# Reordering the passage into eight graph steps, with the first normalisation in three groups

## The diff under test

The lists are reordered up to the steps. On TensorE, `neigh2` comes ahead of most small products (`sv`, `q.0`, `pw2`); normalisation, transposes, coefficients and copies go block by block, in the groups (0, 1), (2), (3); the high products of the first step come in two halves (`hia` for blocks 0 and 1, `hib` for 2 and 3). Softmax inputs are split (`nv`) after the last `sv`, and `soft.0` moves behind `g.1.1`. Blocks 2 and 3 of the adjacency are converted by VectorE in place of one block; the test for low parts is one product and a maximum, with its register load in a stage of its own. In the tail, x is added by TensorE (`base`: an identity times the high and low parts of x), where `awake` products stood; the last statistics and normalisation read PSUM, the vector stage `scatter` is gone, the groups are (0, 1), (2, 3), and ScalarE issues one of the three stores.

```diff
@@ -31,28 +31,30 @@
 
 
 ORDER = {
-    "tensor": """awake.0.16 loop.0 z.0 bt.0 bt.1 awake.6.3 bt.2 z.1 bt.3 loop.1 n1hi.0 rrow chk n1hi.1 n1mid n1low v n1lo.0
-        n1lo.1 pw0 pair2.0 sv.6 pw1 pair2.1 sv.5 q.0 neigh2 sv.4 pw2 q.1 sv.3 q.2 awake.1.2 t1.0 sv.2 sv.1 g.0.0
-        t1.1 sv.0 g.0.1 hi.7 soft.0 g.1.0 lo.7 g.1.1 hi.6 lo.6 q.3 hi.5 soft.1 g.2.0 lo.5 g.2.1 hi.4 edges lo.4 q.4
-        turn hi.3 g.3.0 lo.3 g.3.1 hi.2 lo.2 weights hi.1 g.4.0 lo.1 g.4.1 picked hi.0 lo.0 awake.2.15 t2.0 l2.0
-        t2.1 l2.1 l2.2 l2.3 awake.3.16 score0 gather0 awake.4.2 gather qv.0 score qv.1 awake.4.6 spread turnsum
-        awake.3.3 share awake.5.1 wout awake.5.2 scatter""",
-    "scalar": """w1 xt.0 bh.0 bh.1 z.0 xt.1 bh.2 bt.0 bt.1 bt.2 rdiag bt.3 z.1 w2 mean rrow lowt v vc.1 sig h1.0.0 h1.0.1 pw0
-        h1.1.0 vc.2 sv.6 h1.1.1 pw1 vc.3 triple sv.5 z2 q.0 nv vc.4 sv.4 vc.5 vc.6 vc.7 vc.8 q.1 sv.3 rstd.0.0
-        norm.0.0 q.2 t1.0 sv.2 rstd.0.1 norm.0.1 sv.1 t1.1 sv.0 init soft.0 g.7 even.0 g.6 q.3 rowsum.0 g.5 soft.1
-        edges g.4 even.1 q.4 rowsum.1 g.3 rowsum.2 rowsum.3 w_qv g.2 weights g.1 picked rstd.1.0 norm.1.0 t2.0
-        rstd.1.1 norm.1.1 l2.0 t2.1 l2.1 l2.2 l2.3 rstd.2.0 norm.2.0.0 split3.0 norm.2.0.1 split3.1 rstd.2.1
-        split3.2 rstd.2.2 split3.3 gather.0 qv.0 gather.1 qv.1 exp expand wout rstd.3.0 norm.3.0 rstd.3.1 rstd.3.2""",
-    "vector": """r.0 r.1 same.0 r.2 z.0 r.3 bh.3 same.1 same.2 z.1 same.3 own.0 chk own.1 h1.0.0 h1.0.1 hlo.0.0 h1.1.0
-        hlo.0.1 h1.1.1 hlo.1.0 hlo.1.1 alpha order z2 neigh2.0 stats.0.0 chain.0.0 neigh2.1 norm.0.0 stats.0.1
-        chain.0.1 t1.0 norm.0.1 t1.1 rank.0 init t.7 soft.0 g.7 t.6 recip.0 g.6 t.5 rank.1 soft.1 g.5 t.4 recip.1
-        g.4 t.3 turn g.3 t.2 g.2 t.1 picked weights g.1 login t.0 last.0 stats.1.0 chain.1.0 last.1 norm.1.0
-        stats.1.1 chain.1.1 t2.0 norm.1.1 l2.0 t2.1 l2s.0 l2.1 l2t.0 l2s.1 l2t.1 stats.2.0 chain.2.0 l2.2 shift.2.0
-        l2s.2 l2.3 l2t.2 l2s.3 stats.2.1 l2t.3 chain.2.1 stats.2.2 chain.2.2 norm.2.1 split3.1 norm.2.2 split3.2
-        split3.3 gather.0 leaky gather.1 seg part.0 shares expand part.1 mix wout scatter.0 stats.3.0 chain.3.0
-        scatter.1 shift.3.0 stats.3.1 stats.3.2 chain.3.1 chain.3.2 norm.3.1 norm.3.2""",
+    "tensor": """awake.0.16 loop.0 z.0 bt.0 awake.6.6 bt.1 awake.6.3 z.1 bt.2 loop.1 bt.3 n1hi.0 n1hi.1 chk rrow n1mid haslow
+        n1low n1lo.0 n1lo.1 v pair2.0 pw0 pair2.1 neigh2 pw1 q.0 sv.6 pw2 sv.5 t1.0 t1.1 q.1 sv.4 g0.0 g0.1 sv.3 hia
+        t1.2 t1.3 g0.2 sv.2 q.2 g0.3 hib sv.1 g.1.0 sv.0 lo.7 g.1.1 soft.0 hi.6 lo.6 q.3 hi.5 soft.1 g.2.0 lo.5
+        g.2.1 hi.4 edges lo.4 q.4 turn hi.3 g.3.0 lo.3 g.3.1 hi.2 lo.2 weights hi.1 g.4.0 lo.1 g.4.1 picked hi.0
+        lo.0 awake.2.15 t2.0 l2.0 t2.1 l2.1 l2.2 l2.3 awake.3.16 score0 gather0 awake.4.2 gather qv.0 score qv.1
+        awake.4.6 spread turnsum awake.3.3 share base.0 base.1 wout base.2 base.3 awake.5.1 scatter""",
+    "scalar": """w1 xt.0 bh.0 xt.1 bh.1 z.0 bt.0 bt.1 bt.2 bt.3 z.1 rdiag w2 mean rrow lowt triple v vc.1 sig h1.0.0 h1.0.1
+        h1.1.0 h1.1.1 pw0 z2 pw1 vc.2 q.0 rstd.0.0 sv.6 vc.3 vc.4 norm.0.0 sv.5 t1.0 t1.1 vc.5 q.1 vc.6 vc.7 vc.8
+        sv.4 rstd.0.1 init.0 norm.0.1 rstd.0.2 init.1 norm.0.2 sv.3 t1.2 t1.3 init.2 sv.2 q.2 init.3 sv.1 sv.0 nv
+        g.7 soft.0 even.0 g.6 q.3 rowsum.0 g.5 soft.1 edges g.4 even.1 q.4 rowsum.1 g.3 rowsum.2 rowsum.3 w_qv g.2
+        weights g.1 picked rstd.1.0 norm.1.0 t2.0 rstd.1.1 norm.1.1 l2.0 t2.1 l2.1 l2.2 l2.3 rstd.2.0 norm.2.0.0
+        split3.0 norm.2.0.1 split3.1 rstd.2.1 split3.2 rstd.2.2 split3.3 gather.0 qv.0 gather.1 qv.1 exp expand wout
+        rstd.3.0 norm.3.0 rstd.3.1 norm.3.1 store""",
+    "vector": """r.0 same.0 r.1 r.2 bh.2 r.3 bh.3 same.1 same.2 same.3 z.0 chk z.1 own.0 own.1 h1.0.0 h1.0.1 hlo.0.0 h1.1.0
+        hlo.0.1 h1.1.1 hlo.1.0 hlo.1.1 alpha order z2 conv.0 conv.1 y0.0 y0.1 stats.0.0 chain.0.0 conv.2 y0.2
+        norm.0.0 conv.3 y0.3 stats.0.1 chain.0.1 t1.0 t1.1 stats.0.2 chain.0.2 norm.0.1 norm.0.2 t1.2 init.0 t1.3
+        init.1 init.2 init.3 rank.0 t.7 g.7 soft.0 t.6 recip.0 g.6 t.5 rank.1 soft.1 g.5 t.4 recip.1 g.4 t.3 turn
+        g.3 t.2 g.2 t.1 picked weights g.1 login t.0 last.0 stats.1.0 chain.1.0 last.1 norm.1.0 stats.1.1 chain.1.1
+        t2.0 norm.1.1 l2.0 t2.1 l2s.0 l2.1 l2t.0 l2s.1 l2t.1 stats.2.0 chain.2.0 l2.2 shift.2.0 l2s.2 l2.3 l2t.2
+        l2s.3 stats.2.1 l2t.3 chain.2.1 stats.2.2 chain.2.2 norm.2.1 split3.1 norm.2.2 split3.2 split3.3 gather.0
+        leaky gather.1 seg part.0 shares expand part.1 mix wout stats.3.0 chain.3.0 stats.3.1 shift.3.0 chain.3.1
+        norm.3.0 shift.3.1 norm.3.1""",
     "gpsimd": """const const2 nodes w1 xt.0 const3 xt.1 wd fc w2 negn q.0 q.1 q.2 nv apad g.7 g.6 q.3 g.5 l2sum g.4 q.4 rows
-        g.3 onehot.0 g.2 onehot.1 g.1 weights onehot.2 onehot.3 split3.0 s1""",
+        g.3 onehot.0 g.2 onehot.1 g.1 weights onehot.2 onehot.3 s1 split3.0""",
 }
...
@@ -279,19 +292,19 @@
         PAIR2_BANK = (2, 3, 6, 7)
         Q_BANK = (5, 4, 7, 3, 3)
 
-        SV_BANK = (0, 0, 0, 6, 6, 4, 4)
+        SV_BANK = (2, 2, 2, 6, 6, 6, 6)
         L2_BANK = (4, 0, 4, 0), (6, 7, 2, 6)
 
 
-        SCALAR_CHUNKS = {(0, 0): (2, 3), (0, 1): (6, 7), (1, 0): (2, 3), (1, 1): (6, 7), (2, 0): (0, 1, 2, 3), (2, 1): (),
-                         (2, 2): (), (3, 0): (0, 1, 2, 3), (3, 1): (), (3, 2): ()}
-
-        GROUPS = (((0, 1), (2, 3)),) * 2 + (((0, 1), (2,), (3,)),) * 2
+        SCALAR_CHUNKS = {(0, 0): (1, 3), (0, 1): (5,), (0, 2): (7,), (1, 0): (2, 3), (1, 1): (6, 7), (2, 0): (0, 1, 2, 3), (2, 1): (),
+                         (2, 2): (), (3, 0): (0, 1), (3, 1): (4, 5)}
+
+        GROUPS = ((0, 1), (2,), (3,)), ((0, 1), (2, 3)), ((0, 1), (2,), (3,)), ((0, 1), (2, 3))
 
         VECTOR_LOW = 2
 
         AWAKE = ((0, "ones", 0), (2, "loop2", NB - 1), (4, "t.0", NB - 1), (3, "t2_lo.1", 1), (1, "l2_s.3", 0),
-                 (1, "shares", 0), (0, "bt.0", 0), (0, "conv2.1", 1))
+                 (4, "mix", 1), (0, "bt.0", 0), (4, "loop2", NB - 1))
         QV_BANK = (6, 4)
         SCATTER_BANK = (0, 1, 6, 7)
...
@@ -318,7 +331,7 @@
             engine.wait_ge(loaded[what], 16)
 
         def b_hi_done(engine, a):
-            if a == NB - 1:
+            if a >= 2:
                 engine.wait_ge(dve_done, dve[f"b_hi.{a}", 0])
             else:
...
@@ -347,12 +360,12 @@
             for what in ("xT0", "adj0", "adj1", "adj2", "xT1", "adj3", "w", "w2", "x", "nv", "ends", "l2", "l3"):
                 dst, src = loads[what]
                 sync.dma_start(dst, src).then_inc(loaded[what], 16)
-            for blocks in GROUPS[3]:
-                for a in blocks:
-                    normalized(sync, 3, a)
-                part = slice(blocks[0], blocks[-1] + 1)
-                sync.dma_start(out[:, part], X[:, part]).then_inc(y_stored, 16)
-            sync.wait_ge(y_stored, 16 * len(GROUPS[3]))
+            for a in (0, 1):
+                normalized(sync, 3, a)
+            sync.dma_start(out[:, 0:2], X[:, 0:2]).then_inc(y_stored, 16)
+            normalized(sync, 3, 3)
+            sync.dma_start(out[:, 3:4], X[:, 3:4]).then_inc(y_stored, 16)
+            sync.wait_ge(y_stored, 16 * 3)
 
         @block.gpsimd
...
@@ -639,17 +653,15 @@
                     copy(z2H[:, a], ps[:, PAIR2_BANK[a], :].rearrange("p (b w d) -> p b w d", b=GB, w=2)[:, :, 0, :],
                          scale=r[:, a:a + 1]).then_inc(act_done, 1)
 
-            def t1(h):
-
-                for j in range(2):
-                    ac.wait_ge(pe_done, pe[f"t1.{h}", j])
-                    copy(TH[:, :, block_of(2 * h + j)], turned(j), bias=1.0).then_inc(act_done, 1)
-
-            def init():
-                for a in range(NB):
-                    ac.wait_ge(pe_done, pe[f"g.0.{a // 2}", a % 2])
-                    copy(gH[0][:, a], two_q(a)[:, 0]).then_inc(act_done, 1)
-                    copy(g[0][:, a], two_q(a)[:, 0]).then_inc(act_done, 1)
+            def t1(a):
+
+                ac.wait_ge(pe_done, pe[f"t1.{a}", 0])
+                copy(TH[:, :, block_of(a)], turned(a % 2), bias=1.0).then_inc(act_done, 1)
+
+            def init(a):
+                ac.wait_ge(pe_done, pe[f"g0.{a}", 0])
+                copy(gH[0][:, a], two_q(a)[:, 0]).then_inc(act_done, 1)
+                copy(g[0][:, a], two_q(a)[:, 0]).then_inc(act_done, 1)
 
             def g_high(s):
...
@@ -692,15 +704,19 @@
                 A.activation(rstds[:, mine], logs[:, mine], ACT.Exp, scale=-0.5).then_inc(act_done, 1)
 
             def norm(i, h, block=None):
-                src = X if i == 0 else F
                 ac.wait_ge(dve_done, dve[f"shift.{i}.{h}", 0])
                 for c in SCALAR_CHUNKS[i, h]:
                     a, b = c // GB, c % GB
                     if block not in (None, a):
                         continue
-                    ins = A.activation(X[:, a, b, :], src[:, a, b, :], ACT.Identity, bias=shift[:, c:c + 1],
```

(190 more changed lines are left out.)

40 lines of the change are left out of this document (23 added, 17 removed).

## What the kernel has to compute

```python
# x: (16, 512, 128), adj: (512, 512); layer norm over the last axis after each layer
x = LN(x + L0(x))   # h = relu(h@w_loop + adj @ (h@w_neigh) + b), twice, on x; then (x + h)/2
x = LN(x + L1(x))   # h = x@fc_in.T + b; w_eff = w*clip(d,0,1) @ w.T; alph = sigmoid(alpha); dt = 1/8
                    # 8 times: h += dt*(alph*0.5*(adj@h - h) + h@w_eff - h + x)
x = LN(x + L2(x))   # concat of x, x*rowsum(adj), its squares, and the same with
                    # softmax(relu(nv1 @ nv2)), then @ W + b
x = LN(x + L3(x))   # attention over 256 edges, 4 heads: leaky scores, a softmax per source node,
                    # weighted sum of values, @ W_out.T
```

## Where the time went without the edit

| | before |
|---|---|
| median of 3 executions | 136.66 us (135.69 to 174.35) |
| profiled execution's own time | 137.02 us |
| its span, slowest core | 135.2 us (cores 132.7 to 135.2) |
| TensorE (PE) busy | 118.0 us, 87% |
| VectorE (DVE) busy | 99.3 us, 73% |
| ScalarE (ACT) busy | 69.1 us, 51% |
| GpSimd (POOL) busy | 56.5 us, 42% |
| chain that ended last | PE 70%, ACT 10%, DVE 9%, DMA 5%, issue 4% |

### One profiled run, no edit

The page is one execution under the profiler, slowest core; times in us unless marked ns, Lnnn a source line. Parts: engine busy times, 40 slices in busy tenths (PEclk is TensorE's granted clock), DMA queues, the critical chain, the costliest instruction groups (busy, mean ns, idle before and its releaser), DMA issues.

```text
span 135.2 us, 2504 instructions; the slowest of 8 cores (132.7 to 135.2 us)
## 1 busy us (share of the span) xinstructions
PE 118.0 (87%) x815; PEld 105.8 (78%) x815; DVE 99.3 (73%) x304; ACT 69.1 (51%) x196; POOL 56.5 (42%) x83
## 2 busy tenths in 40 slices
PE   4994998899986899999999999999899998789700
PEld 4984956799865899999999998999699865458500
DVE  0249444759988797799979779998868984685663
ACT  3428551688395818380858354070674953332170
POOL 7735032102039503371676899859930191000000
PEclk9998599999999999999999999999999999999995
DMA  5999800000000000000000210000000000000004
GB/s 133 153 292 320 276 11 5 0 2 7 0 0 0 5 0 0 7 0 0 7 0 0 95 65 0 0 0 5 0 2 0 7 0 0 0 0 0 0 0 155
DMA packets 2478, 5.23 MB, mean 39 GB/s; under 512 B 288, under 2 KB 928, under 8 KB 2464
## 3 DMA queue, kind: packets, MB, share of 16 engines
q1 hardware_dynamic: 2304, 4.53, 12.1%
q0 software_dynamic: 160, 0.52, 1.2%
HBM read 4.53 MB, written 0.52 MB: 37 GB/s over the span
## 4 chain that ended last, share of the span: by engine, by line
PE 70%; ACT 10%; DVE 9%; DMA 5%; issue 4%; SPq 1%; DVEq 0%
PE ps L1108 16%; PE ps L1288 13%; PE ps L1302 13%; PE ps L1339 9%; PE ps L1130 8%; DMA adj_sb<-in_adj 5%; PE ps L1434 3%; PE ps L1422 2%; ACT TH L516 2%; DVE X L868 2%; ACT X L701 2%; PE ps L1525 1%; ACT b_hi L516 1%; PE ps L1218 1%; DVE F L1090 1%
## 5 line engine op out<-in xcount | busy, mean ns | idle before, releaser
L431 POOL TENSOR_TENSOR gL<-g,gH 128x256 fp32r<-128x256 f32 x21 | 16.2, 801 | 16.7 <-ACT gH L516 16.6
L1288 PE MATMUL ps<-gH,BTH 128*128 128x256 f32 x128 | 17.0, 286 | 0.0
L1302 PE MATMUL ps<-gL,BTH 128*128 128x256 f32 x128 | 16.7, 283 | 0.0
L516 ACT ACTIVATE gH<-g 128x256 fp32r<-128x256 f32 x28 | 10.9, 415 | 10.2 <-DVE g L908 9.6
L1302 PEld LDWEIGHTS ps<-gL,BTH 128*128 128x128 f32 x128 | 16.0, 191 | 0.1
L1288 PEld LDWEIGHTS ps<-gH,BTH 128*128 128x128 f32 x128 | 15.9, 190 | 0.1
L908 DVE SCALAR_TENSOR_TENSOR g<-ps,cols,addend 128x256 f32<-128x256 f32 x28 | 12.1, 479 | 3.8 <-PE ps L1302 3.4
L902 DVE SCALAR_TENSOR_TENSOR addend<-g,cols,ps 128x256 f32<-128x256 f32 x32 | 13.1, 469 | 0.0
L1130 PE MATMUL ps<-BTH 128*128 128x512 f32 x47 | 12.5, 400 | 0.0
L1339 PE MATMUL ps<-QH,TH 128*128 128x256 f32 (+1 forms) x40 | 11.2, 280 | 0.5 <-ACT SV L516 0.5
L1339 PE MATMUL ps<-QL,TH 128*128 128x256 f32 (+1 forms) x40 | 11.1, 279 | 0.0
(11 more groups left out here) (261 smaller groups left out, 312.6 us busy)
## 6 DMA issues: line engine op xcount, KB each, us to landing
adj_sb<-in_adj SPq DMA_DIRECT2D x4, 256.0 KB, 6.9
x<-in_x SPq DMA_DIRECT2D x1, 512.0 KB, 9.7
nv<-in_nv_pack SPq DMA_DIRECT2D x1, 512.0 KB, 10.5
l_pack<-in_l_pack SPq DMA_DIRECT2D x1, 512.0 KB, 10.8
x_pack<-in_x_pack SPq DMA_DIRECT2D x1, 384.5 KB, 3.1
x_pack<-in_x_pack SPq DMA_DIRECT2D x1, 256.0 KB, 7.1
w_pack<-in_w_pack SPq DMA_DIRECT2D x1, 256.0 KB, 8.6
out_x<-X SPq DMA_DIRECT2D x1, 256.0 KB, 2.4
```

Source lines behind the costliest of these rows:

```text
L431: G.tensor_tensor(gL[new][:, a], g[new][:, a], raw(gH[new][:, a]), ALU.subtract).then_inc(pool_done, 1)
L516: return A.activation(out_, in_, ACT.Copy, **more)
L1288: T.matmul(wide(a), BTH[:, m, block_of(a)], z[:, m], start=m == 0 and a % 2 == 0, stop=False, skip_group_check=True)
L1302: last = T.matmul(wide(a), BTH[:, m, block_of(a)], zl[:, m], start=False, stop=a % 2 == 1 and m == NB - 1, skip_group_check=True)
```

## Timing with the edit

Slower: a run takes 6.0% more time than it did.

The changed kernel takes 144.5 us (median of 4 runs, 143.59 to 145.47) against 136.57 us before: ratio 1.0604, 95% interval 1.0493 to 1.0716. It is about 8 us slower. Medians count every execution, while a ratio leaves out those in which cores of one die ran slower at a lower clock, and compares with executions of the kernel before from the same rounds, so that it is not quite the quotient of two medians.

The account below looks back on a forecast made before the run. TensorE was taken to bound the kernel almost without a break from 49 to 93 us, leaving only idle time before the steps or in the tail. Sum: 136.66 - 3.2 - 0.5 + 2.2 - 1.3 = 133.9 us, range 131.8 to 136.1 us.

Parts of the forecast that it names:

- About 3.2 us of waits should go before the steps: TensorE, 22 to 50.8 us: of about 5 us of waits, awake products and the moved softmax product, about 3.2 us go.
- The start may give 0.5 us: Start of the kernel: with two adjacency blocks converted on VectorE, it may give 0.5 us.
- TensorE should stall about 2.2 us for the nv split: Ahead of step 6: the later nv split (ScalarE 1.11 us, GpSimd 4.04 us) outlasts TensorE's work, costing about 2.2 us.
- The tail gives 1.3 us: Tail: TensorE adds the residual, VectorE loses two adds of 0.76 us a pair, the last store leaves earlier: about 1.3 us.
- The strongest way to the other side: Residual read from PSUM, late GpSimd split and step 6's low products cost more: stalls of 5 us, not 2.2, give 137 us.

## Afterwards

### Why the prediction was wrong

The forecast was 133.9 us, a small gain; the kernel takes 144.5 us, 8 us more than before.

**The main cause** is the order in which the new lists put small work ahead of what TensorE waits for, not the normalisation in three groups. TensorE's idle time from the products of h1 (the first convolution's result) with the weights w2 to the high products of the second step grew from 2.3 to 6.7 us. The largest part is one place: the late split of nv (the softmax inputs) on ScalarE and GpSimd, and VectorE's rank stage (it orders the attention's edges), which the change had moved to straight ahead of the first addend (what VectorE prepares for the first step, and what the next coefficients wait for). With the split early and rank behind the addend, and all else as changed, the kernel took 139.54 us: about 5 of the 8 us. Rank was never moved alone, so the two are shown as a pair. With the front of TensorE's list and the third pair of small weight products put in better places as well, it took 137.09 us, ratio 1.0088 to the kernel before (interval 1.0049 to 1.0127), while it kept the block by block normalisation, the split first step and the new tail.

**What is left of it** stands in the tail of single cores. With all these moves TensorE's idle time in that passage is 2.2 us, and six cores in the profiled execution span 133.2 to 133.7 us, against a median of 133.4 us before. The other two took 134.8 and 134.9 us: there TensorE's clock fell at about 122 us (granted 0.66 from 121 to 126 us, 1.00 on the other six cores). The last 1.2 us (the ratio of 1.0088) agree with that in size; no run removes them, so this part is read from the traces.

**"About 3.2 us of waits should go before the steps": the step that failed.** I had counted nearly all of TensorE's idle time there (3.4 us from 22 to 50.8 us in the kernel before) and taken it as free to fill. The reorder only exchanged the waits. It pulled the second convolution 2.3 us closer to what precedes it, and then lost 4.0 us between it and the low products of the first step. From the products of h1 with w2 to the second step's high products, the cores took 28.8 us before and 33.4 us after the change. Even with all three repairs the passage takes 29.0 us, so nothing of the 3.2 us was won. One new wait is a chain: the third weight pair is computed into the PSUM bank that the fourth block's coefficients need, so they wait for its copies; they feed the fourth block's copies, the addend, and the next coefficients. With that pair moved ahead of the third block's coefficients the kernel took 142.55 us, and this passage was 1.9 us shorter. The other is the rank stage: TensorE waited 1.2 us for an addend that stood behind it, and not at all with the two exchanged and the nv split early.

**"The start may give 0.5 us": it cost 1.7 us.** The first convolution began at 17.9 us in place of 16.2 us by the median of the cores (on the slowest core at 19.4 in place of 18.0 us, both with a granted clock of 0.91 over the first 20 us). Six more unread products ran between the transposes of the first two adjacency blocks, and the last adjacency transposes came just before the product that needs their copy, so that it waited 0.69 us. With the front's order put back, and two adjacency blocks still converted by VectorE, the first convolution began at 15.3 us and the kernel took 142.81 us.

**"TensorE should stall about 2.2 us for the nv split": right, and too small a bill.** The trace shows 2.1 to 2.2 us on all eight cores. What the sum lacked is what comes behind: on four cores the granted clock fell after the wait (0.57 and 0.64 over 4.3 us on the slowest), and 16 products took 3.07 us in place of 1.92. With unread products in the wait, the clock stayed at 1.00 on all cores and the kernel took 143.14 us. The Trainium skill, "TensorE: Matmul & The Clock Gate", Part 1, says that the array falls to 1.2 GHz when it idles and returns to 2.4 GHz under sustained work; the rows of the four cores agree, while on the other four the clock stayed at 1.00 through the same wait.

**The split's earlier place was not harmless either.** The forecast priced it only as a wait. With the split merely moved earlier the kernel took 145.12 us: GpSimd then ran over VectorE's `perm_ends` (in the rank stage), which went from 0.73 to 2.43 us a pair, and TensorE waited 2.9 us for the addend behind it, with a low clock behind that wait on seven of eight cores. The kernel before had the same effect in sight: the second group's normalising pair took 1.55 us beside that split, and the first group's, ahead of it, 0.59 us. The Trainium skill, "GPSIMD Engine Reference", section Key points, says that GpSimd shares its SBUF interfaces with VectorE and contends with instructions in a two-port mode or with two SBUF inputs. For the addend, which has one of its two tensors in PSUM, the traces agree: four take 1.65 us beside the split and 1.65 us without it. The slowed `perm_ends` reads one tensor from SBUF, and no trace here shows in which mode it runs.

**"The tail gives 1.3 us": right in kind, 0.9 us in size by the median, and not on every core.** On the slowest core the time from the first scatter product to the end of the span fell from 9.6 to 8.2 us (135.2 less 125.6, and 141.8 less 133.6, where the products start in the two timelines). Over the whole stretch from the low products of step 5 to the end the cores gained 0.9 us by the median (71.8 in place of 72.8 us, before rounding). But two of the eight took 73.3 us, 0.5 us more than before: there the granted clock was 0.57 and 0.66 from 128 to 132 us. The sum had no term for this.

**The strongest way to the other side** named the late split, the low products of the second step that wait for GpSimd too, and reading the residual from PSUM, with stalls of 5 us in place of 2.2 and a time of 137 us. The stall at the split stayed at 2.2 us, the low products did not wait, and statistics of four pieces took 0.86 to 0.89 us from PSUM and 0.86 us from SBUF. So the loss did not come that way; it came from waits ahead of the split's, the start and the clock.

### What to carry to other kernels

Idle time on the busiest engine is not in itself a reserve to be filled by reordering: follow, for each stage that moves, what now releases it, down to PSUM banks and to side work that sits before it in another engine's list. Background work on GpSimd, here 4 us, has a cost where it is waited for and another where it overlaps VectorE work that it slows. In this kernel it did no harm beside work that nobody waited for (`perm_ends` behind the addend) and beside the addend, with its operand in PSUM. Look at all cores when the slowest one sets the time: the median core can be level with before while one or two are not. When several list entries change at once, move them back one at a time and in pairs, since one misplaced stage can hide the gain of another: moving the split alone gave 145.12 us, and with rank moved too 139.54 us.
